# Causal mask of the two narrow query blocks: from TensorE products to a VectorE addition

## The edit

The items of width 128 and 256 (`sb < 2`, four of eight in a unit) no longer get their two mask products; the score products of these items close the accumulation. VectorE adds a float32 copy of the mask, which GpSimd makes once, to the diagonal block of both heads in place in the accumulator, and waits for this addition before it takes the maximum. The items of width 384 and 512 stay as they were.

```diff
--- before.py
+++ after.py
@@ -1192,8 +1192,10 @@
         rsum = sc.sb("rsum", [P, RING, 2])
         rinv = sc.sb("rinv", [P, RING, 2])
         causal = sc.sb("causal", [P, P], BF16)
+        causal_v = sc.sb("causal_v", [P, P])
         w_q_in = [sc.sem(f"wq_in{i}") for i in range(2)]
         copied = [sc.sem(f"turn_copied{j}") for j in range(2)]
+        msk = sc.sem("masked")
         (wv_in, wo_in, cz, v_mm, v_ev, vcp, pj, pje, s_s, mx, ex, ri, scl, tps, pvs, cte, ys, ye) = (
             sc.sem(n) for n in (
                 "wv_in", "wo_in", "causal_ready", "v_projected", "v_copied", "v_placed", "projected", "proj_copied",
@@ -1216,6 +1218,7 @@
         def has_unit(i): return i < N
         def has_next(i): return i + 1 < N
         def has_last(i): return i >= 1
+        def by_vec(sb): return sb < 2
         def by_act(j, sb): return (j, sb) in ((0, 3),)
 
         def unit_of(i, it):
@@ -1260,6 +1263,8 @@
 
             pool.affine_select(out=causal[:, :], in_=causal[:, :], compare_op=ALU.is_ge, fill=-1e30, base=0,
                                pattern=[[-1, P]], channel_multiplier=1).then_inc(cz, 1)
+            pool.wait_ge(cz, 2)
+            pool.tensor_copy(causal_v[:, :], causal[:, :]).then_inc(cz, 1)
             ln.gpsimd(pool)
             pool.wait_ge(v_ev, NT)
 
@@ -1308,11 +1313,12 @@
                     pe.wait_ge(pje, 3 * i + 2 + p + 6 * r)
                 for j in range(2):
                     h = slice(HD1 * j, HD1 * j + HD1)
-                    pe.matmul(score[t % 2][:, j, 0:width], q_s[i % 2][p][h, sb * P:(sb + 1) * P],
-                              k_s[i % 2][h, 0:width], start=True, stop=False)
-                for j in range(2):
-                    last = pe.matmul(score[t % 2][:, j, sb * P:width], g.ident16[:, :], causal[:, :],
-                                     start=False, stop=True)
+                    last = pe.matmul(score[t % 2][:, j, 0:width], q_s[i % 2][p][h, sb * P:(sb + 1) * P],
+                                     k_s[i % 2][h, 0:width], start=True, stop=by_vec(sb))
+                if not by_vec(sb):
+                    for j in range(2):
+                        last = pe.matmul(score[t % 2][:, j, sb * P:width], g.ident16[:, :], causal[:, :],
+                                         start=False, stop=True)
                 last.then_inc(s_s, 1)
 
             def turn_of(i, r, it):
@@ -1451,10 +1457,15 @@
         def _(dve):
             ln.vector_stats(dve)
             ln.vector_norm(dve)
+            dve.wait_ge(cz, 3)
 
             def max_of(i, r, it):
                 t, width = ITEMS * i + it, (BLOCKS[it % SB] + 1) * P
                 dve.wait_ge(s_s, t + 1 + 2 * ITEMS * r)
+                if by_vec(it % SB):
+                    diag = score[t % 2][:, :, width - P:width]
+                    dve.tensor_tensor(diag, diag, spread(causal_v[:, :], 1, 2), ALU.add).then_inc(msk, 1)
+                    dve.wait_ge(msk, ITEMS // 2 * i + 2 * (it // SB) + it % SB + 1 + ITEMS * r)
                 dve.tensor_reduce(nmax[:, t % RING, :], score[t % 2][:, :, 0:width], AX_X, ALU.max,
                                   negate=True).then_inc(mx, 1)
```

## What the kernel has to compute

```python
def _L1_attn_ref(x, Wq, Wk, Wv, Wo):
    B, T, D = (1, 512, 128)
    HQ, HKV, HD = (16, 4, 64)
    G = HQ // HKV
    NEG = jnp.float32(-1e+30)
    b, t, _ = x.shape
    q = (x @ Wq).reshape(b, t, HKV, G, HD)
    k = (x @ Wk).reshape(b, t, HKV, HD)
    v = (x @ Wv).reshape(b, t, HKV, HD)
    scores = jnp.einsum('bqhgd,bkhd->bhgqk', q, k) / jnp.sqrt(jnp.float32(HD))
    causal = jnp.tril(jnp.ones((t, t), bool))
    scores = jnp.where(causal, scores, NEG)
    attn = jax.nn.softmax(scores, axis=-1)
    ctx = jnp.einsum('bhgqk,bkhd->bqhgd', attn, v).reshape(b, t, HQ * HD)
    return ctx @ Wo
...
x = x + _L1_attn_ref(_layernorm(x, axis=-1), L1_attn_Wq, L1_attn_Wk, L1_attn_Wv, L1_attn_Wo)
```

## Where the time went without the edit

| | before |
|---|---|
| median of 3 executions | 1084.23 us (1084.17 to 1087.35) |
| the profiled execution's own time | 1089.41 us |
| its span in the profile | 1087.7 us |
| TensorE, matmuls, busy | 953.5 us (88%) |
| VectorE busy | 788.7 us (73%) |
| ScalarE busy | 625.1 us (57%) |
| GpSimd busy | 477.5 us (44%) |
| first and last mask product start | 570.0 and 898.5 us |

### Profiler output for the unedited kernel

How to read it: one execution, slowest core, us unless ns; L and a number is a source line. 1 busy time by engine, 2 the same in 40 slices (tenths; PEclk the granted TensorE clock), 3 DMA queues, 4 the chain that set the end, 5 groups by cost and what they waited for, 6 DMA issues and landing times. The chain is left out here.

```text
span 1087.7 us, 21373 instructions
## 1 busy us (share of the span) xinstructions
PE 953.5 (88%) x6170; PEld 494.0 (45%) x6170; DVE 788.7 (73%) x1673; ACT 625.1 (57%) x1543; POOL 477.5 (44%) x734
## 2 busy tenths in 40 slices
PE   3379999999999998799969999999999996796594
PEld 1112233333333334456644555655555563465394
DVE  7788999999999976576646666656666664986653
ACT  3627888888888883222246556566656652432162
POOL 4221554454454471512025444444545443775452
PEclk9858999999999995599989999999999998886697
DMA  3000000000000000053060000000000000000123
GB/s 85 6 19 15 1 2 2 1 0 0 0 0 0 0 1 1 26 213 125 15 193 16 8 9 15 7 7 14 7 7 7 9 1 1 1 1 10 45 78 100
DMA packets 36108, 28.50 MB, mean 26 GB/s; under 512 B 12344, under 2 KB 33248, under 8 KB 36048
## 3 DMA queue, kind: packets, MB, share of 16 engines
q1 hardware_dynamic: 32896, 16.11, 5.7%
q0 software_dynamic: 3152, 11.65, 2.8%
HBM read 15.14 MB, written 12.61 MB: 26 GB/s over the span
## 5 line engine op out<-in xcount | busy, mean ns | idle before, releaser
L655 DVE TENSOR_REDUCE a_nmax<-a_rows 128x2 f32<-128x1024 f32 x256 | 299.1, 1217 | 15.4 <-PE a_rows L497 12.0
L794 ACT ACTIVATE a_probs<-a_turned 128x512 f32<-128x512 f32 x512 | 269.7, 604 | 46.2 <-PE a_turned L519 44.7
L1275 POOL TENSOR_TENSOR a_prob<-a_prob,a_rinv 128x256 f32<-128x256 f32 (+3 forms) x128 | 159.7, 1253 | 173.2 <-DVE a_rinv L1465 172.9
L1458 DVE TENSOR_REDUCE a_nmax<-a_score 128x2 f32<-128x256 f32 (+3 forms) x128 | 105.5, 825 | 125.5 <-PE a_score L1314 121.5
L1412 ACT ACTIVATE a_prob<-a_score,a_nmax 128x128 f32<-128x128 f32 (+3 forms) x256 | 132.5, 523 | 82.6 <-DVE a_nmax L1458 81.4
L519 PE MATMUL a_turned<-a_q,a_qk 32*128 32x512 bf16 x512 | 138.2, 393 | 5.7 <-ACT a_probs L794 3.9
L482 PE MATMUL a_acc<-a_probs,a_vg 128*32 128x512 f32 x1024 | 141.6, 626 | 0.8 <-ACT a_probs L794 0.7
L497 PE MATMUL a_rows<-a_qk 32*128 32x512 bf16 x512 | 111.9, 402 | 13.4 <-DVE a_nmax L655 5.9
L1311 PE MATMUL a_score<-a_k_s,a_q_s 64*128 64x384 f32 (+3 forms) x512 | 103.6, 481 | 2.2 <-ACT a_prob L1412 1.3
L519 PEld LDWEIGHTS a_turned<-a_q,a_qk 32*128 32x128 bf16 x512 | 35.1, 91 | 154.4 <-ACT a_probs L794 128.9
L1471 DVE COPY a_pt<-a_turn 128x128 f32<-128x128 f32 (+3 forms) x224 | 92.1, 447 | 1.4 <-PE a_turn L1325 1.4
(11 more groups left out here) (340 smaller groups left out, 1608.3 us busy)
## 6 DMA issues: line engine op xcount, KB each, us to landing
xs_sorted<-m_blank POOLq DMA_DIRECT2D x9, 975.0 KB, 4.4
m_m_w<-L_ffn_w SPq DMA_DIRECT2D x8, 512.0 KB, 7.8
a_wq<-L_attn_Wq SPq DMA_DIRECT2D x16, 128.0 KB, 2.2
c_xs<-xs_sorted SPq DMA_DIRECT2D x23, 65.0 KB, 1.8
g_X<-x SPq DMA_DIRECT2D x4, 256.0 KB, 3.7
g_m_wgu<-L_ffn_gate_up_proj SPq DMA_DIRECT2D x8, 128.0 KB, 2.1
a_wk<-L_attn_Wk SPq DMA_DIRECT2D x32, 32.0 KB, 2.0
c_yg<-y_tokens SPq DMA_DIRECT2D x4, 256.0 KB, 3.6
```

The source lines that it names most:

```text
L655: dve.tensor_reduce(nmax[i % 2][:, p // 2, (p % 2) * 2:(p % 2) * 2 + 2], rows[n % 2][:, :, :], AX_X, ALU.max, negate=True).then_inc(row_ou ...
L794: act.activation(probs[:, (tb % 2) * 4 + j, :], turned[n % 3][:, :], ACT.Exp, scale=float(HD0) ** -0.5).then_inc(turn_out, 1)
L1275: pool.tensor_tensor(pr, pr, spread(rinv[:, t % RING, :], 2, width), ALU.mult).then_inc(scl, 1)
L1458: dve.tensor_reduce(nmax[:, t % RING, :], score[t % 2][:, :, 0:width], AX_X, ALU.max, negate=True).then_inc(mx, 1)
```

## On the chip

Change in run time: +0.53%.

| | before | after |
|---|---|---|
| median of 6 executions each | 1085.02 us (1082.82 to 1089.58) | 1090.05 us (1089.01 to 1093.65) |
| ratio to before, with its 95% interval | | 1.0053 (1.0033 to 1.0073) |
| the profiled execution's own time, its span | 1089.41 us, 1087.7 us | 1089.01 us, 1087.3 us |

What follows compares the result with a forecast made beforehand. The prediction took TensorE to set the pace in the causal attention; 32 stalled turns, each 0.09 us later, add 2.9 us to 1084.2 us, giving 1087.0 us, 8 times in 10 between 1080.5 and 1092.0.

Steps and rivals of the forecast that it cites:

- VectorE has room: Causal attention: in a 70 us stretch TensorE is busy for 70.00 us, VectorE for only 43.67 us.
- The addition at 0.42 us: VectorE, narrow items: the mask addition over 256 columns takes 0.42 us, like the reduction over the same columns.
- the handover behind it, put at 0.08 us: VectorE, between the mask addition and the reduction waiting for it: some 0.08 us, so the reduction starts 0.29 us late.
- The stalled turn at 1.93 us after the scores: TensorE's turn waiting for VectorE's copy: stalls 0.33 us, starts 0.09 us later than before, at 32 places.
- The removed products are worth 64 x 0.12 = 7.7 us: TensorE, attention: four removed mask product pairs in each of 16 units, 0.12 us each, 7.7 us of work.
- the way to the other side: Attention: short additions or timely copies keep TensorE's stream full, gaining all 7.7 us, 1076.5 us; faster had chance 0.22.
- The exponentials and divisions have room, the wide items keep their order: Attention: exponentials and divisions have over 0.5 us of room, and the wide items' order is unchanged.

## Looking back

### Why the prediction was right, and where its terms were off

The forecast was 1087.0 us (1080.5 to 1092.0), 2.9 us slower; measured were 1090.05 us and a ratio of 1.0053, 3.6 to 7.9 us slower. The way and the mechanism were right, the size was too small.

**Main cause: shown.** VectorE works its list in order, and the addition on an item of width 128 stands ahead of the copies that free the turn buffer (where TensorE transposes the probabilities) that TensorE wants next. The second turn behind such scores started 1.97 us after them instead of 1.84 us, with TensorE standing for 0.26 us; this comes twice in a unit, and a unit took 21.40 us instead of 21.10 us. From the first residual addition of the attention to the last it was 314.9 us instead of 310.9 us. With the addition on the items of width 128 alone it took 315.0 us, the whole loss; on the items of width 256 alone 308.7 us, a gain; and with all additions, but VectorE's copies put ahead of the one on the width of 128, 308.2 us (some 2 us less than before rather than 2.7 us, if the whole attention is counted). So it is neither the number of additions nor their work in the accumulator that costs time, but the place of one of them in VectorE's order.

**"VectorE has room": true and no help.** In 70 us of the attention VectorE was busy for 43.67 us before, and for 45.65 to 48.44 us in four such stretches after. It had over 21 us to spare, and yet one 0.43 us addition in front of a 0.41 us copy held TensorE up. At that place the room was small: before, the first copy mostly started 1.16 us after the scores and with its 0.41 us and a handover of 0.14 us released TensorE after 1.71 us, for a turn that started after 1.84 us, so 0.13 us of room.

**The addition at 0.42 us: right.** It took 428 ns, and the handover behind it, put at 0.08 us, took 0.04 us. The Trainium skill, in "VectorE: DVE Perf Modes", section "The TRN2 errata", has a float32 addition of N elements at (N + 151) / 0.96 ns; for 256 elements that is 424 ns, an estimate by this formula, and this trace agrees with its 428 ns. The reduction behind it was forecast 1.03 us after the scores and came after 1.01 us.

**The stalled turn at 1.93 us after the scores: it was 1.97 us, the term of the sum that was mis-sized.** Two errors went against each other. The copies did not start at 1.49 us after the scores but at 1.42 us: the reduction came at 1.01 us and the copies 0.41 us behind it, where the forecast took 0.46 us. That 0.46 us came from the place that was read (692.62 to 693.08), one of four in the trace before with the copies 1.20 us after the scores; with one exception the rest have 1.16 us, so 0.41 us there too, and against these the copies started 0.26 us late. And the time from their start to TensorE's turn was put at 0.38 us for the copy and 0.06 us for the handover, while it was 697.45 - 696.90 = 0.55 us: 0.41 us for one copy (the mean of the 256-wide ones), whose half of an overlapped pair had been read as 0.38 us, and 0.14 us for the handover. Per place the turn was 0.13 us late and not 0.09 us, which is what 0.26 us less 0.13 us of room leaves: 32 x 0.13 = 4.2 us, where the forecast had 2.9 us. The work behind that turn came 0.15 us late (2.65 us after the scores instead of 2.50 us), which gives the 0.30 us of a unit.

**"The removed products are worth 64 x 0.12 = 7.7 us": too high.** This was the step for the way to the other side, a kernel of 1076.5 us. With both products and additions left out, and so with the mask missing on the narrow items, the attention took 306.7 us, 4.2 us less, and a unit 20.80 us instead of 21.10 us, 0.07 to 0.08 us for each of its four pairs. The distance from the pair's start to the next turn's start was 0.12 us, but without the pair this turn took 0.59 us instead of 0.53 us until the next scores. The Trainium skill, in "TensorE: Matmul & The Clock Gate", section "Back-to-back issue gap", gives an isolated product of 128 columns about 56 ns at 2.4 GHz, so by estimate 0.11 us for a pair, and about 81 ns, so 0.16 us for a pair, in a stream that loads weights for each product. The starts in the trace before (0.12 us) agree with the first figure; what the removal gave (0.07 to 0.08 us) agrees with neither, and the measurement decides. Even without any addition the whole kernel gained only 0.2%. The error did not move the forecast time, since at the stalled turn the copies set the start, whatever TensorE has saved before it.

**"The exponentials and divisions have room, the wide items keep their order": right.** After the change TensorE waited in the attention for nothing new but the copies; the waits of its weight loads for the exponential, 9.1 us from 600 to 860 us before (TensorE's products went on meanwhile), were gone.

**What was not foreseen: some 2 us behind the attention.** From the last residual addition to the end it is the same code, but it took 176.9, 178.0 and 176.9 us in the traces of kernels with all products, and 178.4 to 179.6 us in the five traces of kernels that had fewer. Between 61 and 100 us behind that addition TensorE was granted 0.72 or 0.73 of its clock in the three traces with all products, and 0.62 after the change; the sixteen turns there spread over 38.5 us instead of 35.4 us. With the attention's 4.2 us this makes about 6.2 us, inside the measured 3.6 to 7.9 us. Counted in one piece, from the attention's first turn (that of the normed rows) to the end of the program, the trace after the change has 541.0 us, and the three with all products 534.3 to 535.1 us. The additional 2 us would also explain why the kernel with additions on the items of width 256 alone, 2.2 us faster in the attention, was not faster as a whole (ratio 1.0013, 0.9997 to 1.0029). The kernel with the copies put first has 534.3 us from the attention's first turn to the end, as much as with all products, so by its trace it should be no slower than before, and it was slower by 0.1 to 4.0 us. What this rest is stays open; in its one trace the part ahead of the attention, which no change touches, varies as it does in all kernels (545.1 to 553.3 us). Nor did a run show why the clock behind the attention depends on the products inside it.

### What to carry to other kernels

Moving work from a full engine to one with spare time pays only if the receiving engine has room at that point of its list: look at what stands behind the new instruction, and how long before its reader would wait. Here 0.43 us ahead of a copy with 0.13 us of room cost 0.30 us (2.65 us from the scores to the work behind the second turn, against 2.35 us with no mask at all), twice what two removed pairs of products had saved (2.50 us to 2.35 us), while the same instruction in front of copies with more room cost nothing. And price a removed matmul by the distance over several instructions with and without it, not by the distance to its next neighbour's start, which can give part of it back.

### What the runs showed of the hardware

- A float32 turn of four blocks right behind float32 products took 0.59 us until the next scores, behind a pair of bf16 products 0.53 us.
- VectorE's in-place addition of 128x256 float32 in the accumulator took 428 ns, and the reduction that waits for it started 0.47 us after its start, so the wait of VectorE for itself cost 0.04 us.
- From the end of VectorE's copy to TensorE's dependent turn it was about 0.14 us (696.90 + 0.41 to 697.45), against 0.04 to 0.05 us from the modelled end of TensorE's scores to VectorE.
- TensorE's granted clock in identical code behind the attention was 0.72 and 0.73 of full speed in a stretch of 39 us when the attention had all its products, and 0.61 to 0.66 when some were gone. The Trainium skill, in "TensorE: Matmul & The Clock Gate", Part 1, has a clock of two levels that follows how busy the engine has been; the traces agree on the levels (0.50 and 1.00 in slices of 3 us inside that stretch), and the kernels differ ahead of the stretch only in what the engines did in the attention. Which part of that sets the clock no run shows.
